# Two transfers of the attention stage issued four steps earlier in SyncE's program

## The chip, the core and the metric

The kernel runs on one core of a Trainium2 chip. The metric is the device time of one execution in microseconds (us), as the median of several runs. A core has five instruction streams that run on their own and meet only at semaphores: TensorE (PE, matrix multiplications), VectorE (DVE), ScalarE (ACT), GpSimd (POOL) and SyncE (SP), which in this kernel issues nearly all DMAs. Each stream is executed in its written order. A wait on a semaphore holds everything that is written behind it in the same stream.

## The reference, cut to what matters

The input is `x` of 8 sequences of 512 rows with 256 features (4096 rows). Three blocks are added to it in turn: a feed-forward, an attention, the same feed-forward again.

```
x = x + 0.5 * ffn(layernorm(x))
x = x + attn(layernorm(x))
x = x + 0.5 * ffn(layernorm(x))

attn: q, k, v = proj(W_q), proj(W_k), proj(W_v)        # 16 heads of 16
      scores = q @ k.T / sqrt(16), causal mask
      out = softmax(scores) @ v;  return out @ W_o.T
ffn:  shared swiglu (hidden 1024) + top-2 of 16 routed experts (hidden 256)
```

The change lies in the attention block, at the place where its results leave for the second feed-forward: the rows `x2` (after the residual) and their layer-normalised form `xn2`, which the second feed-forward reads.

## The kernel before

The attention (`attention`, L1589) works in chunks of 512 rows, one sequence each (`NB_` = 8), and in each chunk in 4 groups of 4 heads (`NG` = 4), so in 32 groups. All five streams unroll the same double loop, `for i in ROUNDS: for s in range(UN)`, with 11 steps `s` in a round `i`; `c, gr = i // NG, i % NG` are the chunk and the place in it. Each kind of work has a fixed place (i, s) in this grid, and it is this written order, stream by stream, that decides what stands behind what. There is no scheduler.

In round `i` PE computes the scores of group i+1 in row form (`score1`, L2184, L2188), from which DVE takes the row maxima (`maxima`, L2056). When all maxima of a group are there, PE transposes them (`turn_max`, L2215, step 2), DVE negates them into the tile `mT` (`shift`, L2065), and SP copies `mT` into two extra rows of the queries of the group with an 8 KB transfer: `lay_max`, L1789, also at step 2. Only then can PE compute the scores of group `i` again, transposed and with the maximum subtracted (`score2`, L2204). Score unit 0 of group `i` is at step 6 of round `i` (`LAG` = 6), and it waits for the transfer with

```
if n == 0:
    pe.wait_ge(max_ld[G % 2], 16 * (G // 2 + 1))
```

ACT takes the exponentials into `pT` (L1963), GpSimd sets the masked part to zero (L1879), and PE multiplies them by the values (`weigh`, L2258, step 8).

SP's other work in a round: at step 4 `lay_out` (L1761), nine transfers that lay the queries and keys of group i+3 out (`fa_qT<-at_hiT` and others); at step 10 `take_out`, which moves the output and the sums of a group (L1799 and L1800, `at_av`, `at_sums`); at steps 2 and 4 of every second round the reciprocals (L1807, L1814). Once per chunk there are also four transfers of 512 KB and more that belong to whole chunks: the load of a later chunk of x1 (L1749), the store of x2 (L1853, in the rounds with gr = 2, step 10), the store of the transposed rows (L1849), and the pair that the change touches: the store of `xn2` (L1857) and the load of the next residual rows into `xres` (`load_res`, L1752), both at step 3 of the round with gr = 0.

The pair may be issued when GpSimd has written all of `xn2` (`normed2`): it normalises at steps 6 to 9 of the round with gr = 3 (`normalize2`, L1889), four instructions of one 128-row tile each. The load also waits until the store of x2 from the same tile has landed (`x2_st`). `xres` is needed by DVE two rounds later, at gr = 2 (`residual`).

All of these transfers go through SP's one DMA queue and are carried by the same 16 DMA engines.

Of the kernel before, what the change touches and what calls it, by code (L numbers as in the profile page):

```python
# [1588 lines left out]
def attention(nc, z, g, dram, att):  # L1589
# [4 lines left out]
    NB_ = z.B  # L1594
# [26 lines left out]
    def max_of(i, s):  # L1621
        return ours(i, 0, TG) if s == AT_MAX else None

    def proj_of(i, s):
        return ours(i + AHEAD, 0, TG) if s == AT_PROJ else None
# [21 lines left out]
    def half_of(i):  # L1647
        c = ours(i // NG if i % NG == 3 else i // NG - 1, 0, NB_)
        return (c, i % NG % 3) if i % NG in (1, 3) and c is not None else None
# [10 lines left out]
    with ExitStack() as ctx:  # L1660
# [20 lines left out]
        xn2 = m.sb("xn2", [P, CT, D])  # L1681
# [42 lines left out]
        normed2 = m.sem("normed2")  # L1724
        x2_st = m.sem("x2_st")
        xn2_st = m.sem("xn2_st")
# [11 lines left out]
        def gone(kind, of):  # L1738

            i = AUX[kind, of]  # L1740
            return aux_free[i % RINGX], i // RINGX + 1

        def rows(ap, c):
            return ap[bass.ds(c * CHUNK, CHUNK), :].rearrange("(t p) d -> p t d", p=P)

        @block.sync
        def _(sp):
            def load_x1(c):
                sp.dma_start(x1[:, 1 - c % 2], rows(dram.x1, c)).then_inc(x1_ld[c % 2], 16)  # L1749

            def load_res(c):
                sp.dma_start(xres[:], rows(dram.x1, c)).then_inc(xr_ld, 16)  # L1752

            def lay_out(G):

                u, s = G % 2, G % KEEP
                hi, lo = hiT[:, u, :].bitcast(F32), loT[:, u, :].bitcast(F32)
                q, k = qT[:, s].bitcast(F32), kT[:, s].bitcast(F32)

                def put(dst, src):  # L1760
                    sp.dma_start(dst, src).then_inc(laid[s], 16)  # L1761

                def part(qp, kp, r):

                    if qp is not None:
                        put(q[32 * r:32 * r + 32, :, :], qp[0:HD, :])
                    if kp is not None:
                        for a in range(2):
                            to = 32 * r + DK * a
                            put(k[to:to + DK, a:HG:2, :], kp[HD + 32 * a:HD + 32 * a + 32, :])  # L1770

                if G >= KEEP:
                    sp.wait_ge(s2_done, (G - KEEP + 1) * UN)
                else:
                    sp.wait_ge(cleared, G + 1)
                sp.wait_ge(hi_done, G + 1)
                part(hi, hi, 0)
                if G >= AHEAD:
                    part(hi, None, 1)
                    part(None, hi, 2)  # L1780
                sp.wait_ge(*gone("proj", G))
                part(None, lo, 1)
                if G >= AHEAD:
                    part(lo, None, 2)

            def lay_max(G):

                sp.wait_ge(*gone("max", G))
                sp.dma_start(qT[ROWS:LAST_ROWS, G % KEEP, :, :].bitcast(F32),  # L1789
                             mT[0:HG * CT, G % 2, :].bitcast(F32)).then_inc(max_ld[G % 2], 16)  # L1790

            def take_out(G):

                c, gr = G // NG, G % NG
                sp.wait_ge(o_ev, G + 1)
                if c >= 1:
                    sp.wait_ge(scaled, 2 * (c - 1) + gr // 2 + 1)
                at, to = (gr % 2) * HD, (gr % 2) * HG * 8
                sp.dma_start(av[at:at + HD, gr // 2, :], oT[0:P:2, G % 2, :]).then_inc(o_ld[G % 2], 16)  # L1799
                sp.dma_start(sums[to:to + HG * 8, gr // 2, :], oT[1:P:2 * DK, G % 2, :]).then_inc(o_ld[G % 2], 16)  # L1800

            def send(c, k):

                sp.wait_ge(rc, 2 * c + k + 1)
                if c >= 1:
                    sp.wait_ge(scaled, 2 * (c - 1) + k + 1)
                sp.dma_start(dram.rec[k].rearrange("h (x n) -> (h x) n", x=8), turned[:, k, :]).then_inc(rec_out, 16)  # L1807

            def fetch(c, k):

                sp.wait_ge(rec_out, 16 * (2 * c + k + 1))
                if 2 * c + k > 0:
                    sp.wait_ge(scaled, 2 * c + k)
                sp.dma_start(rec[:],  # L1814
                             dram.rec[k].rearrange("h (o n) -> h o n", o=1).to_broadcast([H // KD, DK, CHUNK])
                             ).then_inc(rec_in, 16)


            for u in range(2):
                sp.sem_inc(x1_ld[u], 16)  # L1820
            sp.dma_start(wo[:], dram.W_o.rearrange("(k p) n -> p k n", p=P)).then_inc(wo_in, 16)
            load_res(0)
            sp.wait_ge(picked, 1)
            sp.dma_start(kT[ROWS:LAST_ROWS].bitcast(F32).rearrange("p s (g a) n -> p (s g) (a n)", a=2),
                         pick[:].rearrange("p (o a) n -> p o (a n)", o=1).to_broadcast([2, KEEP * HG // 2, 2 * CHUNK])
                         ).then_inc(ones_in, 16)

            for i in ROUNDS:
                c, gr = i // NG, i % NG
                for s in range(UN):  # L1830
                    if max_of(i, s) is not None:
                        lay_max(i)
                    if gr == 1 and s == 3 and 2 <= c + 3 < NB_:
                        sp.wait_ge(normed1, c + 2)
                        if c + 3 == 6:
                            sp.wait_ge(g.last_st, 32)
                        load_x1(c + 3)
                    if s == AT_SEND and half_of(i) is not None:
                        send(*half_of(i))
                    if s == AT_FETCH and half_of(i) is not None:  # L1840
                        fetch(*half_of(i))
                    if s == AT_PROJ and proj_of(i, s) is not None:
                        lay_out(proj_of(i, s))
                    if s == AT_WEIGH + 2 and 0 <= i - 1 < TG:
                        take_out(i - 1)
                    if gr == 1 and s == 10 and 0 <= c - 2 < NB_:
                        for k in range(KD):
                            sp.wait_ge(*gone("turn2", (c - 2, k)))
                        sp.dma_start(dram.xnT[:, :, bass.ds((c - 2) * CHUNK, CHUNK)], xnT2[:]).then_inc(xnT2_st, 16)  # L1849
                    if gr == 2 and s == 10 and 0 <= c - 1 < NB_:  # L1850
                        for u in range(2):
                            sp.wait_ge(*gone("out", (c - 1, u)))
                        sp.dma_start(rows(dram.x2, c - 1), xres[:]).then_inc(x2_st, 16)  # L1853

                    if gr == 0 and s == 3 and 0 <= c - 2 < NB_:
                        sp.wait_ge(normed2, c - 1)
                        sp.dma_start(rows(dram.xn, c - 2), xn2[:]).then_inc(xn2_st, 16)  # L1857
                    if gr == 0 and s == 3 and 1 <= c - 1 < NB_:
                        sp.wait_ge(x2_st, 16 * (c - 1))
                        sp.wait_ge(normed2, c - 1)  # L1860
                        load_res(c - 1)
            sp.wait_ge(x2_st, 16 * NB_)
            sp.wait_ge(xn2_st, 16 * NB_)
            sp.wait_ge(xnT2_st, 16 * NB_)
            sp.wait_ge(ones_in, 16)
# [514 lines left out]
```

## Time and profile before

| what | value |
|---|---|
| time, median of 3 runs | 1571.28 us (1568.19 to 1571.4) |
| profiled execution, its own time | 1568.19 us |
| its span | 1566.0 us |
| busy: PE, DVE, ACT, POOL | 1466.1, 960.9, 662.3, 594.4 us |
| mean granted clock of PE | 0.968 of full speed |

The attention stage lies between about 590 and 1050 us of the span. The page divides the span into 40 slices of 39 us and gives the busy share of each in tenths:

```profile
PE   4999999999989979999999999948999999999998
DVE  4678855555545657677677666316774455565566
PEclk9999999999999989999999999858999999999999
DMA  9696989535385953354555454224396344347841
```

A 9 stands for 90% or more. PEclk is the clock that was granted to PE, in tenths of full speed (2.4 GHz; the lower level is 1.2 GHz). In a timeline a row has the start, the duration, the engine, the line and the tiles as out<-in; SPq marks SP's issues of DMAs, whose duration is that of the issue alone and not of the transfer. In brackets stands how long the engine was idle before and what released it. A row of the view by stretches has the stretch, its length, the busy time of PE, PEld (weight loads), DVE, ACT and POOL with the number of instructions of each as (x...), and then PEclk, the DMA engines' mean busy share and the GB/s that they moved.

### The profile page before, as it was taken

Reading aid. Unit: us, or ns where it says so; the run is one execution under the profiler, and the core shown is the slowest. Engines: PE = TensorE matmul, PEld = TensorE weight load, DVE = VectorE, ACT = ScalarE, POOL = GpSimd, SP = SyncE. Lnnn points to the kernel's source line nnn. Section 1 sums busy time; section 2 is a strip of 40 time slices with the busy share of each in tenths; the row PEclk is TensorE's granted clock in tenths of the full one; section 3 lists DMA queues with packets and bytes.
Section 4 is the critical chain, followed back from the end, with each engine's and each line's share of the span. In section 5 each row is a group of like instructions: output and inputs, shape, how many; then the busy total and the mean of one; then the engine's idle time right before and its main releaser. Section 6 shows DMA issues by size and latency. Waiting matters only on the chain. (4 is left out here: it accounts for less than half of the span.)

```text
span 1566.0 us, 29057 instructions
## 1 busy us (share of the span) xinstructions
PE 1466.1 (94%) x8999; PEld 1195.1 (76%) x9032; DVE 960.9 (61%) x2015; ACT 662.3 (42%) x1338; POOL 594.4 (38%) x836
## 2 busy tenths in 40 slices
PE   4999999999989979999999999948999999999998
PEld 4888888888878766667766666537888888888887
DVE  4678855555545657677677666316774455565566
ACT  2334444343433535665665566514322333443332
POOL 4618830233323023464466444403487033333100
PEclk9999999999999989999999999858999999999999
DMA  9696989535385953354555454224396344347841
GB/s 316 249 365 227 347 318 353 190 107 183 106 293 169 333 150 93 90 130 117 141 135 128 118 127 121 80 96 144 129 343 227 111 145 127 123 153 249 284 143 54
DMA packets 176804, 286.32 MB, mean 183 GB/s; under 512 B 20754, under 2 KB 125714, under 8 KB 176418
## 3 DMA queue, kind: packets, MB, share of 16 engines
q1 hardware_dynamic: 134914, 206.83, 41.8%
q0 software_dynamic: 19104, 56.64, 9.8%
q10 hardware_dynamic: 22656, 21.11, 4.6%
q8 instruction: 81, 1.33, 0.3%
q14 instruction: 49, 0.40, 0.1%
HBM read 144.20 MB, written 110.36 MB: 163 GB/s over the span
## 5 line engine op out<-in xcount | busy, mean ns | idle before, releaser
L1408 PE MATMUL f_bank<-f_xparts,f_sw 128*128 128x512 f32 x1536 | 382.0, 398 | 12.4 <-DVE f_sw L1333 9.2
L1408 PEld LDWEIGHTS f_bank<-f_xparts,f_sw 128*128 128x128 f32 x1536 | 287.3, 193 | 69.0 <-issue 12.2
L963 POOL DMA_INDIRECT outputs_by_choice<-f_yr,f_home x160 | 153.4, 959 | 394.5 <-DVE f_yr L1359 338.4
L2056 DVE TENSOR_REDUCE at_mx<-at_ps 128x1 f32<-128x384 f32 (+3 forms) x352 | 213.9, 632 | 111.9 <-PE at_ps L2188 104.7
L1963 ACT ACTIVATE at_pT<-at_ps 128x512 f32<-128x512 f32 (+1 forms) x352 | 194.4, 559 | 71.6 <-PE at_ps L2204 62.7
L1879 POOL TENSOR_SCALAR_AFFINE_SELECT at_pT<-at_pT 128x128 f32<-128x128 f32 (+2 forms) x352 | 124.2, 361 | 221.1 <-ACT at_pT L1963 216.7
L931 POOL DMA_INDIRECT rows_by_slot<-f_xq,slot x128 | 145.2, 1134 | 111.5 <-DVEq L1152 73.2
L1250 DVE TENSOR_TENSOR f_hid<-f_sil,f_bank 128x512 f32<-128x512 f32 x128 | 87.9, 687 | 145.1 <-PE f_bank L1408 104.8
L2204 PE MATMUL at_ps<-fa_qT,fa_kT 98*128 98x256 f32 (+3 forms) x512 | 172.4, 390 | 4.6 <-DMA fa_qT<-at_mT 2.5
L1348 DVE TENSOR_TENSOR f_sil<-f_sil,f_bank 128x256 f32<-128x256 f32 x160 | 67.4, 421 | 163.0 <-ACT f_sil L1056 160.0
L1038 ACT CAST f_hparts<-f_hid 128x512 fp32r<-128x512 f32 x128 | 79.4, 620 | 201.6 <-DVE f_hid L1250 185.3
L1424 PE MATMUL f_bank<-f_sw,f_hparts 128*128 128x256 f32 x1024 | 147.2, 287 | 9.3 <-ACT f_hparts L1038 8.4
L2184 PE MATMUL at_ps<-fa_kT,fa_qT 96*128 96x512 f32 (+2 forms) x384 | 146.6, 398 | 9.8 <-DMA fa_kT<-at_loT 7.8
L1424 PEld LDWEIGHTS f_bank<-f_sw,f_hparts 128*128 128x128 f32 x1024 | 139.3, 192 | 19.4 <-ACT f_hparts L1038 9.6
L1034 ACT ACTIVATE f_sil<-f_bank 128x512 f32<-128x512 f32 x128 | 76.4, 597 | 155.0 <-PE f_bank L1408 137.0
L1056 ACT ACTIVATE f_sil<-f_bank 128x256 f32<-128x256 f32 x160 | 61.6, 385 | 172.6 <-PE f_bank L1496 172.6
L1266 DVE TENSOR_TENSOR f_hparts<-f_hid,f_hparts 128x512 fp32r<-128x512 f32 x128 | 88.3, 690 | 41.7 <-ACT f_hparts L1038 37.7
L1496 PE MATMUL f_bank<-f_ring,f_hparts 128*128 x320 | 100.7, 396 | 7.1 <-SPq L730 7.1
L2204 PEld LDWEIGHTS at_ps<-fa_qT,fa_kT 98*128 98x128 f32 x512 | 90.1, 202 | 9.5 <-ACT at_pT L1963 5.5
L1064 ACT CAST f_hparts<-f_bank 128x256 fp32r<-128x256 f32 x160 | 59.7, 373 | 84.0 <-PE f_bank L1472 72.7
L1496 PE MATMUL f_bank<-fa_whi,f_hparts 128*128 x320 | 94.8, 418 | 0.0
L1496 PE MATMUL f_bank<-f_whi,f_hparts 128*128 x320 | 93.9, 415 | 0.1
(231 smaller groups left out, 2511.7 us busy)
## 6 DMA issues: line engine op xcount, KB each, us to landing
f_ring<-weights_in_parts SPq DMA_DIRECT2D x32, 768.0 KB
weights_in_parts<-fa_whi SPq DMA_DIRECT2D x30, 768.0 KB, 8.4
f_rawx<-rows_by_slot ACTq DMA_DIRECT2D x152, 128.0 KB
f_whi<-weights_in_parts SPq DMA_DIRECT2D x16, 768.0 KB
fa_ew<-in_L_ffn_routed_w_dram SPq DMA_DIRECT2D x42, 256.0 KB, 5.1
rows_by_slot<-zero POOLq DMA_DIRECT2D x10, 1024.0 KB, 22.1
f_xq<-xn_rows POOLq DMA_DIRECT2D x32, 256.0 KB
fa_ew<-outputs_by_choice SPq DMA_DIRECT2D x8, 1024.0 KB, 10.3
```

The costliest lines, as they stand in the source:

```text
L931: nc.gpsimd.indirect_dma_start(dram.xs, bass.IndirectOffsetOnAxis(ap=g.slot[:, at:at + 1], axis=0), xq[:, h % 4, t, :], None).then_inc(sca ...
L963: nc.gpsimd.indirect_dma_start(dram.yk, bass.IndirectOffsetOnAxis(ap=home[:, i:i + 1], axis=0), yr[:, i % 4, :], None).then_inc(y_st[i % 4 ...
L1250: v.tensor_tensor(hid[:, j % 2], sil[:, j % 2, :], psB[j % 2][:, :], ALU.mult).then_inc(h_done, 1)
L1266: v.tensor_tensor(hparts[:, j % 2, 1], hid[:, j % 2], hparts[:, j % 2, 0], ALU.subtract).then_inc(h_lo, 1)
L1408: ins = pe.matmul(ps[j % 2][:, :], sw12[:, wp, k, w, j * P:(j + 1) * P], xparts[:, u, xp, k, :], start=(i == 0), stop=(i == 3 * KD - 1))
L1424: pe.matmul(psO[t], hparts[:, j % 2, 0, t * P:(t + 1) * P], sw3[:, wp, j, :], start=(j == 0 and wp == 0 and t % 2 == 0), stop=False, skip_ ...
L1496: ins = pe.matmul(rUp[r % 2][:, :], xsP[:, r % 2, xp, k * P:(k + 1) * P], w[:, bass.ds(base + k * 2 * RH, 2 * RH)], start=(n == 0), stop=( ...
L1879: p.affine_select(out=own, in_=own, compare_op=ALU.is_ge, fill=0.0, base=0, pattern=[[0, heads], [1, P]], channel_multiplier=-1).then_inc( ...
L1963: s_.activation(pT[:, i % SLOTS, 0:w], ps2[i % RING2][:, 0:w], ACT.Exp).then_inc(ex_done, 1)
L2056: v.tensor_reduce(own, ps1[i % RING1][:, 0:heads * w].rearrange("p (j a x) -> p j a x", a=min(heads, 2), x=w), AX.X, ALU.max).then_inc(mx_ ...
L2184: pe.matmul(ps[:, j * w:(j + each) * w], qT[0:ROWS, G % KEEP, (h + j) // 2, qi * P:w], kT[0:ROWS, G % KEEP, h + j:h + j + each, 0:w], star ...
L2204: ins = pe.matmul(ps[:, j * w:(j + 1) * w], kT[0:LAST_ROWS, G % KEEP, h + j, ki * P:(ki + 1) * P], qT[0:LAST_ROWS, G % KEEP, (h + j) // 2, ...
```

## The change

The pair moves from step 3 of the round with gr = 0 to step 10 of the round before (gr = 3), for the same chunk, with the same waits. Step 10 comes after the fourth normalisation on GpSimd (step 9) and behind `take_out` of the same step.

```
-                    if gr == 0 and s == 3 and 0 <= c - 2 < NB_:
-                        sp.wait_ge(normed2, c - 1)
-                        sp.dma_start(rows(dram.xn, c - 2), xn2[:]).then_inc(xn2_st, 16)
-                    if gr == 0 and s == 3 and 1 <= c - 1 < NB_:
-                        sp.wait_ge(x2_st, 16 * (c - 1))
-                        sp.wait_ge(normed2, c - 1)
-                        load_res(c - 1)
+                    if gr == 3 and s == 10 and 0 <= c - 1 < NB_:
+                        sp.wait_ge(normed2, c)
+                        sp.dma_start(rows(dram.xn, c - 1), xn2[:]).then_inc(xn2_st, 16)
+                    if gr == 3 and s == 10 and 1 <= c < NB_:
+                        sp.wait_ge(x2_st, 16 * c)
+                        sp.wait_ge(normed2, c)
+                        load_res(c)
```

On SP, at the border of two chunks, the difference of the two programs reads so (L1856 after the change is L1857 before; `at_mT` are the negated maxima, `at_xn` is xn2, `at_xres` the residual rows, `at_hiT` the part that `lay_out` spreads):

```order
 L1799 DMA at_av<-at_oT 64x512
 L1800 DMA at_sums<-at_oT 32x1x64
-L1789 DMA fa_qT<-at_mT 2x8x128
-L1857 DMA xn_rows<-at_xn 128x4x256
-L1752 DMA at_xres<-x_rows 128x4x256
+L1856 DMA xn_rows<-at_xn 128x4x256
+L1752 DMA at_xres<-x_rows 128x4x256
+L1789 DMA fa_qT<-at_mT 2x8x128
 L1761 DMA fa_qT<-at_hiT 32x2x512
 L1761 DMA fa_kT<-at_hiT 16x2x512 x2
```

The small transfer of the maxima stood ahead of the pair and now stands behind it; nothing else changes places. This piece occurs six times in the program.

PE's program is the same in both. At the same border, the last rows before, and in the end, the first matrix multiplication that needs the maxima (the L2204 of 128x512, `fa_qT` being the queries with the maxima in them):

```order
L2204 MATMUL at_ps_1<-fa_qT,fa_kT 128x256 x2
L2269 MATMUL at_psX<-ident,fa_xn 128x128 x4
L2184 MATMUL at_ps_2<-fa_kT,fa_qT 128x384
L2188 MATMUL at_ps_2<-at_maskq,at_identb 128x128
L2204 MATMUL at_ps_0<-fa_qT,fa_kT 128x256 x2
L2229 MATMUL at_psX<-fa_xnT,fa_wqk 128x512 x6
L2184 MATMUL at_ps_0<-fa_kT,fa_qT 128x384
L2188 MATMUL at_ps_0<-at_maskq,at_identb 128x128
L2204 MATMUL at_ps_1<-fa_qT,fa_kT 128x128 x4
L2184 MATMUL at_ps_1<-fa_kT,fa_qT 128x384
L2188 MATMUL at_ps_1<-at_maskq,at_identb 128x128
L2204 MATMUL at_ps_0<-fa_qT,fa_kT 128x512
```

The rows ahead of the last belong to the group before or to the next group's maxima and do not need the small transfer; the transposition L2215 whose result becomes the small transfer stands three rows ahead of this piece. Nothing moved.

In the last rounds there are no new groups and so no maxima to transfer. SP's program there, before the change:

```order
L1799 DMA at_av<-at_oT 64x512
L1800 DMA at_sums<-at_oT 32x1x64
L1857 DMA xn_rows<-at_xn 128x4x256
L1752 DMA at_xres<-x_rows 128x4x256
L1799 DMA at_av<-at_oT 64x512
L1800 DMA at_sums<-at_oT 32x1x64
```

After the change the same rows stand in the same order: between the old and the new place of the pair SP has nothing else to issue there.

## Rows read from the trace of the kernel before

**Rows 1.** Busy time by engine, attention stage: us, then busy (x count), PEclk, DMA, GB/s.

```profile
640.00:1000.00 360.00, 356.79 (x2574) 243.86 (x2593) 247.70 (x506) 219.33 (x406) 171.03 (x368) 1.00 0.47 121
```

**Rows 2.** PE's waits, 640 to 1003 us: total us, times, longest.

```profile
PE at_ps L2204 <- DMA fa_qT<-at_mT: 1.1, 2, 0.9
```

**Rows 3.** SP's issues where the change is, in order of time: start, us.

```profile
803.39 0.61 SPq L1800 DMA_DIRECT2D at_sums<-at_oT  x1
...
804.26 0.70 SPq L1789 DMA_DIRECT2D fa_qT<-at_mT  x1
...
805.01 0.41 SPq L1857 DMA_DIRECT2D xn_rows<-at_xn  x1
...
805.52 0.45 SPq L1752 DMA_DIRECT2D at_xres<-x_rows  x1
...
806.67 0.58 SPq L1761 DMA_DIRECT2D fa_qT<-at_hiT  x1
```

**Rows 4.** The engines beside it: last normalisation, negated maxima, their first use.

```profile
800.83 1.22 POOL L1889 TENSOR_SCALAR at_xn<-at_xres,fa_mv,fa_rstd 128x256 f32<-128x256 f32 x1
...
803.97 0.27 DVE L2065 TENSOR_SCALAR at_mT<-at_psX 16x128 fp32r<-16x128 f32 x1
...
806.75 0.48 PE L2204 MATMUL at_ps<-fa_qT,fa_kT 98*128 98x512 f32 x1
```

**Rows 5.** Issue of the sums and first use of the maxima, three other chunks.

```profile
697.37 0.61 SPq L1800 DMA_DIRECT2D at_sums<-at_oT  x1
...
701.31 0.48 PE L2204 MATMUL at_ps<-fa_qT,fa_kT 98*128 98x512 f32 x1
...
749.77 0.61 SPq L1800 DMA_DIRECT2D at_sums<-at_oT  x1
...
754.01 0.48 PE L2204 MATMUL at_ps<-fa_qT,fa_kT 98*128 98x512 f32 x1
...
909.43 0.61 SPq L1800 DMA_DIRECT2D at_sums<-at_oT  x1
...
912.35 0.48 PE L2204 MATMUL at_ps<-fa_qT,fa_kT 98*128 98x512 f32 x1
```

**Rows 6.** Issue and use of the maxima with nothing large near; a use that waited.

```profile
792.83 0.71 SPq L1789 DMA_DIRECT2D fa_qT<-at_mT  x1
...
794.85 0.50 PE L2204 MATMUL at_ps<-fa_qT,fa_kT 98*128 98x512 f32 x1
...
635.53 0.68 SPq L1789 DMA_DIRECT2D fa_qT<-at_mT  x1
...
637.54 0.50 PE L2204 MATMUL at_ps<-fa_qT,fa_kT 98*128 98x512 f32 x1 [0.91 <-DMA fa_qT<-at_mT]
```

**Rows 7.** Rates while the pair of 512 KB is moved; columns as rows 1.

```profile
805.95:807.50 1.55, 1.55 (x12) 1.17 (x12) 1.27 (x3) 1.41 (x3) 0.06 (x1) 1.00 0.99 307
...
807.50:809.00 1.50, 1.50 (x13) 0.99 (x16) 1.32 (x3) 1.49 (x4) 1.11 (x3) 1.00 0.88 202
...
809.00:809.70 0.70, 0.70 (x10) 0.14 (x5) 0.70 (x2) 0.51 (x1) 0.02 (x1) 1.00 1.05 372
```

**Rows 8.** DMA issues and us to landing: store at 805.01, layout at 806.67, layout at 728.9.

```profile
xn_rows<-at_xn SPq DMA_DIRECT2D x1, 512.0 KB, 3.4
...
fa_qT<-at_hiT SPq DMA_DIRECT2D x1, 128.0 KB, 4.7
...
fa_qT<-at_hiT SPq DMA_DIRECT2D x1, 128.0 KB, 2.7
```

**Rows 9.** Short stops and granted clock; two spans between issues of the maxima.

```profile
636.00:638.50 2.50, 1.59 (x10) 1.02 (x9) 2.08 (x5) 1.02 (x2) 0.63 (x1) 1.00 0.04 10
...
638.50:642.00 3.50, 3.50 (x20) 1.02 (x22) 1.26 (x2) 1.36 (x3) 0.88 (x3) 0.51 0.52 120
...
975.50:978.00 2.50, 1.26 (x8) 0.94 (x8) 2.38 (x6) 1.08 (x2) 1.15 (x3) 1.00 0.01 3
...
635.53:648.37 12.84, 11.93 (x81) 7.06 (x82) 7.89 (x15) 6.74 (x13) 3.29 (x10) 0.87 0.42 96
...
792.83:804.26 11.43, 11.43 (x86) 7.46 (x85) 7.96 (x15) 7.77 (x15) 8.96 (x16) 1.00 0.45 104
```

## Prediction

> **What bounds the kernel now.** I read the page's slices first: TensorE (PE) is busy nearly throughout, so the question is what the changed stage, the attention, waits for. From 640 to 1000 us PE is busy 356.8 of 360.0 us at the full clock (2.4 GHz) [rows 1]. There is almost no slack in this stage: a microsecond in which PE stands still is a microsecond of the kernel. The waits of PE name one DMA as the thing that it waits for in these 360 us: the negated row maxima, `fa_qT<-at_mT`, an 8 KB transfer, 1.1 us in two waits [rows 2]. So the stage runs with that small transfer arriving just in time, and the change is to the queue that issues it.
>
> At the point of the change SyncE (SP) issues, in this order, the sums, the maxima, the store of xn2, the load of the residual, and then the layout of the next group [rows 3]. The releasers stand in rows 4: DVE finishes mT at 804.24, SP issues the maxima at 804.26, and PE uses them at 806.75, 2.49 us later, without a recorded wait. How much of that is needed? Where nothing large lies near and PE is ready early, PE starts 2.02 us after the issue (792.83 to 794.85), and 2.01 us where it demonstrably waited (635.53 to 637.54) [rows 6]. So 2.02 us is the transfer's own latency and the spare time here is under half a microsecond.
>
> **The change part by part.** No transfer, wait or byte is added. Two DMAs of 512 KB each, the store L1857 and the load L1752, move ahead of the maxima, seven times as a pair and once, in the last chunk, the store alone. Six of them have a maxima transfer behind them (before the groups 8, 12, 16, 20, 24, 28); the seventh and the lone store fall in the tail, where the order on SP stays as it is, and I cost them at nothing: the same SP instruction still waits for the same normalisation.
>
> *The waits that move along.* SP now asks for normed2 before it issues the maxima. GpSimd ends the last normalisation at 800.83 + 1.22 = 802.05 and SP has finished issuing the sums at 803.39 + 0.61 = 804.00 [rows 3, 4], so the wait is over by 1.95 us and costs nothing; the wait for the x2 store asks for one issued a group earlier, also nothing. If GpSimd were late by more than that, the maxima and then PE would be late by the excess.
>
> *SP's own time.* The pair takes from 805.01 to 805.52 + 0.45 = 805.97, about 1.0 us with the gap [rows 3]. From 804.00 the maxima can be issued at about 805.1 instead of 804.26. By itself this puts the first use at 805.1 + 2.02 = 807.1 against 806.75: 0.35 us.
>
> *The queue behind the pair.* This is the large term. All three transfers go through SP's one DMA queue. In the trace of before, with the store issued at 805.01, the DMA engines move 307 GB/s from 805.95 to 807.5, 202 to 809 and 372 to 809.7 [rows 7]: 0.48 + 0.30 + 0.26 = 1.04 MB, the pair's 1.05 MB, done about 4.7 us after the store's issue. What SP issued next, the 128 KB layout at 806.67, landed 4.7 us later; the same DMA with nothing large ahead of it lands in 2.7 us [rows 8]. So what is issued behind the pair does wait for it. The maxima now stand there. From the last byte to the semaphore the store of 512 KB alone shows some 0.6 us more (moved in about 2.7 us at these rates, landed in 3.4 [rows 7, 8]). PE therefore has its maxima 4.7 + 0.6 = 5.3 us after the store's issue, and the store's issue comes 0.1 us after the end of the sums' issue.
>
> Bounds of this term: below, the maxima are not held at all, 1.0 + 2.02 = 3.0 us after the store's issue; above, they land no sooner than the layout did, 806.67 + 4.7 = 811.37, or 6.3 us after it. I take 5.3, nearer the upper row, since the layout carried 128 KB of its own and more layout beside it.
>
> Time that PE has, from the end of the sums' issue to the first L2204 that uses the maxima: 806.75 - 804.00 = 2.75 [rows 3, 4]; at the other places 701.31 - 697.98 = 3.33, 754.01 - 750.38 = 3.63, 912.35 - 910.04 = 2.31 [rows 5]. The two places that are not shown (at 857 and 962) repeat the first, and I count 2.75 for them. Sum over six: 3.33 + 3.63 + 2.31 + 3 x 2.75 = 17.5 us. Needed: 6 x (0.1 + 5.3) = 32.4 us. PE stands still 32.4 - 17.5 = 14.9 us, in six stops of 1.8 to 3.1 us. With the ends of the bounds: 1.9 us (the four tighter places alone) and 6 x 6.4 - 17.5 = 20.9 us.
>
> The Trainium skill, "DMA: Bandwidth & Descriptors", section "Anatomy of one DMA — SWDGE (gpsimd) path", gives a DMA on GpSimd's path as 2.0 us plus bytes over 436 GB/s; for 1.06 MB that is an estimate of 4.4 us where I take 5.3. By it the stops would sum to 9.5 us. The measured rates here are lower (202 GB/s while the load is read), so the rows decide.
>
> *The clock.* Around the short stop at 637 PE was busy 1.59 of 2.50 us, and from 638.5 on the granted clock is the lower level, 1.2 GHz, for nearly all of 3.5 us; around 976 PE was busy only 1.26 of 2.50 us and the clock stayed at 2.4 GHz [rows 9]. A stop of about 1 us thus sometimes brings the clock down. The new ones are two to three times as long, so I expect it nearly every time. Price: from one issue of the maxima to the next, at the same point of a chunk's cycle, it took 12.84 us with the drop and 11.43 without [rows 9], with the same 2.0 us from issue to use in both [rows 6]; so 1.4 us a drop, six of them 8.4 us. Bounds: none (0), or two stretches at the lower level for a stop (16.9).
>
> The Trainium skill, "TensorE: Matmul & The Clock Gate", section "HAM oscillation — how this bites in real kernels", says that waits for DMA which recur in a loop can throw PE back to the lower clock each time and that every return costs again. The trace of before has both outcomes [rows 9]. By that rule the 8.4 us belong in the sum; a reading by stops alone would leave them out.
>
> *What it gives back.* The layout of group G+3 no longer stands behind the pair; PE shows no wait for it in this stage (its only DMA wait is for the maxima [rows 2]), so this is worth nothing. PE has 3.2 us idle in all of 360 [rows 1], so little can be made up later either; that is also the most a gain could come to.
>
> **Sum.** 14.9 + 8.4 = +23.3 us. The profiled execution took 1568.19 us (span 1566.0), the median of the runs is 1571.28; on the median this is 1594.6, and I say 1594.
>
> **Rivals.**
> - *The stops come, the clock holds.* +14.9 us, 1586. For it: the stop at 976 left the clock alone. Against it: the new stops are longer.
> - *Not slower: the small transfer slips past.* It has so few rows (2x8x128) that it may use few DMA engines, whose share of the pair may be done early, or be served between the pair's pieces. Then only SP's 1.0 us counts: it decides from the point where issue plus 2.02 us passes the use, +1.9 us at four places and nothing at two: 1573, no measurable change. For it: mean rates say nothing of single engines. Against it: the layout's 4.7 us against 2.7. The Trainium skill, "DMA: Bandwidth & Descriptors", section "Queues, rings and completion order", says that completion is not FIFO per issuing engine but that descriptors start in ring order; the first half speaks for this rival, the second against it.
> - *Longer still.* The maxima land with the layout's lateness and the clock stays low for two stretches: 20.9 + 16.9 = +38 us, 1609.
> - *Faster.* Removing the pair from ahead of the layout uncovers a gain that no wait shows; at most the 3.2 us of idle time: 1568.
>
> **How the numbers follow.** Forecast 0.55; stops without clock 0.23; small transfer free 0.13; longer still 0.06; faster 0.03. The forecast's own range, by the spread of the landing (5.0 to 5.7 us) and of four to eight drops, is 1589 to 1601. The range of all reaches down through the second case to 1580 and up to 1602. About 0.2%, or 3 us, is what a measurement of this kernel can tell from no change: the third case lies within it nearly always. Slower 0.86, same 0.10, faster 0.04.
>
> **What would show it.** Right: in each of six places PE waits 1.8 to 3.1 us for `fa_qT<-at_mT`, some 13 to 17 us in all, each mostly followed by a stretch at 1.2 GHz, and the attention stage grows by the whole difference. The issue of the maxima follows the load by under 0.1 us at five of the six places. Wrong: no DMA wait on PE at these places (the small transfer was not held), waits without drops of the clock, or a wait of SP for GpSimd's normalisation ahead of the pair. A longer tail or second feed-forward would mean that I looked at the wrong stage.

## The result and the profile after

The changed kernel takes 1592.09 us (median of 4 runs, 1590.19 to 1601.67) against 1569.74 us (4 runs, 1566.07 to 1571.4) for the kernel before: 22.4 us more. The ratio is 1.0158 with a 95% interval of 1.012 to 1.0198. Measured again later beside other runs of before it was 1.0161 (1.0115 to 1.0206), with 27.4 us between the medians (1592.76 and 1565.38). It is slower, as forecast (+23.3 us, 1594).

First the page of the changed kernel, to be laid beside the page of before: the busy times of the engines and the granted clock in 40 slices.

```profile
span 1581.5 us, 29090 instructions
...
PE 1472.6 (93%) x9032; PEld 1197.0 (76%) x9032; DVE 962.9 (61%) x2015; ACT 663.3 (42%) x1338; POOL 597.8 (38%) x836
...
PEclk9999999999999989999999999866999999999999
```

The page alone hides the cause: busy times grow by a few us and the clock's digits hardly differ, since a round of the attention (one pass of the outer loop, 11 to 15 us) is shorter than a slice. The same stretch of the attention as in [rows 1], with the same columns, says where the time went:

```profile
640.00:1000.00 360.00, 343.45 (x2413) 232.81 (x2406) 234.71 (x476) 206.60 (x382) 163.95 (x346) 0.96 0.46 117
```

PE's waits over it, as in [rows 2] (us in total, times, longest):

```profile
PE at_ps L2203 <- DMA fa_qT<-at_mT: 15.6, 6, 3.1
```

In the same 360 us PE now does 2413 instructions instead of 2574, is idle for 16.6 us instead of 3.2, and its mean clock is 0.96 instead of 1.00. The one DMA that it waited for before, twice, it now waits for six times, 15.6 us in all. (L2203 is L2204 of before: the changed program is one line shorter.)

The timeline at one of the six places, which answers to [rows 3, 4] (start, duration, engine):

```profile
807.86 0.61 SPq L1800 DMA_DIRECT2D at_sums<-at_oT  x1
...
808.51 0.44 SPq L1856 DMA_DIRECT2D xn_rows<-at_xn  x1
808.53 0.27 DVE L2064 TENSOR_SCALAR at_mT<-at_psX 16x128 fp32r<-16x128 f32 x1
...
809.04 0.46 SPq L1752 DMA_DIRECT2D at_xres<-x_rows  x1
809.55 0.95 SPq L1789 DMA_DIRECT2D fa_qT<-at_mT  x1
...
814.17 0.50 PE L2203 MATMUL at_ps<-fa_qT,fa_kT 98*128 98x512 f32 x1 [2.65 <-DMA fa_qT<-at_mT]
```

The maxima are ready at 808.80 and are issued at 809.55, directly behind the load, and PE uses them 4.62 us after their issue instead of 2.49. And the clock behind this place, by stretches (columns as in [rows 1]):

```profile
812.00:815.10 3.10, 0.93 (x4) 0.59 (x5) 0.50 (x2) 0.39 (x1) 0.64 (x1) 1.00 0.88 249
815.17:818.50 3.33, 3.33 (x16) 1.60 (x18) 1.83 (x3) 1.92 (x4) 0.88 (x3) 0.50 0.47 112
```

After 3.1 us in which PE was busy for 0.93, the granted clock is 0.50 (1.2 GHz) while PE has work all the time.

The length of a round is the best measure of both together: from one transposition of the maxima on PE (L2215; L2214 in the changed kernel) to the next. Of 31 rounds in the attention, those outside the six places agree within 0.3 us in the two traces, but for the ones named below.

| round of group | 8 | 12 | 16 | 20 | 24 | 28 | sum | more than before |
|---|---|---|---|---|---|---|---|---|
| before | 12.77 | 12.77 | 12.79 | 12.79 | 12.75 | 12.06 | 75.93 | |
| changed | 15.20 | 16.74 | 17.24 | 17.55 | 17.09 | 17.84 | 101.66 | 25.7 |
| changed, second trace | 16.39 | 16.51 | 17.50 | 17.55 | 17.31 | 16.86 | 102.12 | 26.2 |

The other rounds: two of gr = 1 became 1.5 and 1.4 us longer (a drop of the clock there, see the end), and the round of group 29 became 1.8 us shorter, since PE waits in it before and not after. One round at the start, before the pair moves for the first time, was 2.2 us longer in the trace of before.

### The profile page after: what moved, and what is told of

It is laid out like the page before. It is cut to its first block and busy times, and to the rows that moved or that the text cites. A ratio compares the mean times of both kernels' runs of the same rounds, so it can differ in the third digit from the quotient of the medians.

```text
span 1581.5 us, 29090 instructions
## 1 busy us (share of the span) xinstructions
PE 1472.6 (93%) x9032; PEld 1197.0 (76%) x9032; DVE 962.9 (61%) x2015; ACT 663.3 (42%) x1338; POOL 597.8 (38%) x836
## 5 line engine op out<-in xcount | busy, mean ns | idle before, releaser
L2203 PE MATMUL at_ps<-fa_qT,fa_kT 98*128 98x256 f32 (+3 forms) x512 | 176.1, 397 | 19.1 <-DMA fa_qT<-at_mT 16.9
L2203 PEld LDWEIGHTS at_ps<-fa_qT,fa_kT 98*128 98x128 f32 x512 | 91.9, 206 | 24.8 <-DMA fa_qT<-at_mT 18.6
```

Source lines behind the costliest of these rows:

```text
L2203: ins = pe.matmul(ps[:, j * w:(j + 1) * w], kT[0:LAST_ROWS, G % KEEP, h + j, ki * P:(ki + 1) * P], qT[0:LAST_ROWS, G % KEEP, (h + j) // 2, ...
```

## The experiments

The theories: *queue order* (the maxima wait in SP's queue for what SP issued before them; the stop costs its length and, behind it, the clock) against *SP's own issue time*, *a fixed cost per transfer*, *shared DMA engines* (whoever issues the pair, the engines are busy), and *stops alone* (no share of the clock).

**Each half of the pair alone.** Only the store moves, or only the load; the other stays at its old place.

```diff
 # e1_store_only, against the changed kernel
-                    if gr == 3 and s == 10 and 1 <= c < NB_:
-                        sp.wait_ge(x2_st, 16 * c)
-                        sp.wait_ge(normed2, c)
-                        load_res(c)
+                    if gr == 0 and s == 3 and 1 <= c - 1 < NB_:
+                        sp.wait_ge(x2_st, 16 * (c - 1))
+                        sp.wait_ge(normed2, c - 1)
+                        load_res(c - 1)
```

Expected of the store alone: 

> Only the store of xn2 moves to the earlier place; the load of the residual stays where it was. Queue order (whatever SP issued before the maxima is moved first): 512 KB stand ahead, landing 3.4 us after the issue as in the kernel before, so the first use comes 3.5 us after the sums' issue instead of 2.3 to 3.6: stops of 0 to 1.2 us, about 3.6 us in all, one to three drops of the clock at 1.8 us, +4 to +9 us against before. SP's own issue time alone: 0.5 us plus 2.02 us is inside the time that PE has at five of six places, below +0.5 us.

Expected of the load alone: 

> Only the load of the residual moves to the earlier place, the store stays. Queue order: a load of 512 KB landed 3.9 to 4.8 us after its issue in the kernel before, so the first use comes about 4.5 us after the sums' issue: stops of 0.9 to 2.2 us, 9.5 us in all, four drops of the clock at 1.8 us, +10 to +17 us, clearly more than the store alone. If only bytes counted, the load would cost the same as the store. SP's own issue time alone: below +0.5 us.

Measured: the store alone 1564.98 us beside 1564.42 for before, ratio 1.001 (0.9993 to 1.0028); the load alone 1572.45, ratio 1.0065 (1.0041 to 1.0089). One place of each, first the store alone, then the load alone (start, duration of the issue):

```profile
856.90 0.44 SPq L1856 DMA_DIRECT2D xn_rows<-at_xn  x1
857.38 0.68 SPq L1789 DMA_DIRECT2D fa_qT<-at_mT  x1
...
860.09 0.50 PE L2203 MATMUL at_ps<-fa_qT,fa_kT 98*128 98x512 f32 x1
```

```profile
855.86 0.38 SPq L1752 DMA_DIRECT2D at_xres<-x_rows  x1
856.28 0.70 SPq L1789 DMA_DIRECT2D fa_qT<-at_mT  x1
...
859.87 0.50 PE L2203 MATMUL at_ps<-fa_qT,fa_kT 98*128 98x512 f32 x1 [1.04 <-DMA fa_qT<-at_mT]
```

Behind the store the maxima are used 3.19 us after its issue, behind the load 4.01 us after its; over the places where PE waited it is 3.2 to 3.3 and 3.7 to 4.0. The six rounds grow by 2.8 and 5.5 us, and the clock does not fall behind any of the twelve stops, none of which is over 1.3 us. The pair together costs 25.7 us, three times the two halves: the first half is absorbed by the time that PE has, and the clock fell behind stops of 1.9 us and more, at eleven of the twelve places in the two traces of the changed kernel. I had the store's arrival about right (3.5) but its price too high (+4 to +9 us; measured nothing). The load's arrival came earlier than the 4.5 us that I had, and its price, +10 to +17 us, was met at the lower end at most: 8.0 us between the medians, 6.4 to 13.9 by the interval. SP's issue time cannot explain the load: it is as long as the store's.

**Two small stores in place of the pair.** The kernel before, and at the new place two stores of 32 KB to a scratch tensor.

```diff
+                    if gr == 3 and s == 10 and 1 <= c < NB_:
+                        for u in range(2):
+                            sp.dma_start(dram.probe[bass.ds((2 * c + u) * P, P), :], g.zero[:, 0:64]
+                                         ).then_inc(probe_st, 16)
```

> The kernel before, with two small stores (32 KB each, from a tile of zeros to a scratch tensor of their own) issued at the place to which the change moved the pair. They take SP the same time to issue and add about the same fixed latency, but hardly any bytes. Queue order: 64 KB take under 0.3 us; the first use is at most 0.4 us later at the four tight places, 0 to +2 us against before. If a fixed cost for each transfer ahead held the maxima (2 us for each), stops of 2 us and more, +12 us or more.

Measured: 1568.19 beside 1566.57 us, ratio 1.0006 (0.9982 to 1.0031). At five of the six places PE shows a wait of 0.2 to 0.5 us for the maxima, and uses them 2.0 to 2.1 us after their issue, as with nothing ahead. The six rounds grow by 3.0 us. So a transfer ahead has no fixed cost of the order of 2 us; SP's issue time is real, and at 3 us for all six places (I had put it at 1.9) below what the timed runs can tell.

**The pair directly behind the maxima.** In the kernel before, the pair's step 3 becomes step 2.

```diff
-                    if gr == 0 and s == 3 and 0 <= c - 2 < NB_:
+                    if gr == 0 and s == 2 and 0 <= c - 2 < NB_:
```

> The pair stands at step 2, directly behind the maxima instead of directly ahead of them: 13 steps of distance are reduced to one exchange with the maxima. Queue order: no stops, within 0.2% of before. If the early transfer itself did the damage (its traffic beside PE's work, or its collision with the outputs of the group), it would be slower than before by some us, since it starts at almost the same time as in the changed kernel.

Measured: 1564.95 beside 1564.42 us, ratio 1.0002 (0.9983 to 1.0021); the six rounds sum to 75.87 us, as before. The edit changed nothing: SP has nothing to do between the two steps, the pair stood directly behind the maxima already, and SP's program is instruction for instruction that of before. So this run tests no theory, and its expectation was wrong that the pair would start almost as early as in the changed kernel. It is one more measurement of before. What it repeats is that the pair, issued 0.75 us behind the maxima as in [rows 3], does not hold them.

**The maxima on another queue.** The pair stays where the change put it; at the six places ScalarE issues the maxima.

```diff
+                    if i % NG == 0 and s == 3 and 2 * NG <= i < TG:
+                        act.wait_ge(*gone("max", i))
+                        s_.dma_start(qT[ROWS:LAST_ROWS, i % KEEP, :, :].bitcast(F32),
+                                     mT[0:HG * CT, i % 2, :].bitcast(F32)).then_inc(max_ld[i % 2], 16)
```

> The changed kernel with the pair on SP as it is; only the transfer of the maxima, at the six places, is issued by ScalarE on its own DMA queue (step 3), with almost the same point in time. Queue order: the maxima are alone in their queue and are used 2.0 to 2.5 us after their issue, the stops shrink to under 1 us and the kernel comes to +2 to +8 us against before (ScalarE loses 0.7 us a place for the issue). Shared engines: the use comes 3.5 us or more after the issue, as in e3, and the kernel stays at +12 us or more.

Measured: 1569.5 beside 1565.38 us, ratio 1.0018 (0.9998 to 1.0038). The loss is all but gone. Two places of its timeline, one without and one with a stop:

```profile
748.73 0.44 SPq L1856 DMA_DIRECT2D xn_rows<-at_xn  x1
749.27 1.64 SPq L1752 DMA_DIRECT2D at_xres<-x_rows  x1
749.85 0.66 ACTq L2032 DMA_DIRECT2D fa_qT<-at_mT  x1
...
752.33 0.48 PE L2207 MATMUL at_ps<-fa_qT,fa_kT 98*128 98x512 f32 x1
...
963.81 0.44 SPq L1856 DMA_DIRECT2D xn_rows<-at_xn  x1
964.26 0.65 ACTq L2032 DMA_DIRECT2D fa_qT<-at_mT  x1
964.35 0.45 SPq L1752 DMA_DIRECT2D at_xres<-x_rows  x1
...
968.96 0.50 PE L2207 MATMUL at_ps<-fa_qT,fa_kT 98*128 98x512 f32 x1 [2.25 <-DMA fa_qT<-at_mT]
```

At 749.85 the maxima are issued 1.1 us behind the store and are used 2.48 us later without a wait; at another place they take 4.70 us on their own queue. Over the six it is 2.5 us three times, 3.4 and 3.5, and 4.7.

The time is what queue order forecast, but the run does not show that the queue is the cause, since ScalarE also issues the maxima earlier than SP could: 0.03 us after they are ready, where SP in the changed kernel took 0.7 to 1.6 us, and at every place before the load has been fully issued. The trace's records of single DMA packets tell what passed what; the maxima are 16 packets of 512 bytes, the pair 1024 of 1 KB. Before the first packet of the maxima, 475 to 494 of the pair's packets had started at four places, about the store's 512; none at the place where ScalarE was ahead of the pair; and 706 at the slowest. With the store alone ahead of them in SP's queue (e1_store_only) it was 476 to 499. So at the four places the queue of their own let the maxima go ahead of the load, which SP had not finished issuing, but not ahead of the store.

**The pair on ScalarE's queue.** The maxima stay on SP; ScalarE waits for the normalisation and issues the pair at the new place.

```diff
+                    if gr == 3 and s == 10 and 0 <= c - 1 < NB_:
+                        act.wait_ge(normed2, c)
+                        s_.dma_start(rows(dram.xn, c - 1), xn2[:]).then_inc(xn2_st, 16)
+                    if gr == 3 and s == 10 and 1 <= c < NB_:
+                        act.wait_ge(x2_st, 16 * c)
+                        s_.dma_start(xres[:], rows(dram.x1, c)).then_inc(xr_ld, 16)
```

> The pair stays at the earlier place, but ScalarE issues it on its own DMA queue; the maxima stay on SP's. Queue order: the maxima are no longer behind the pair in their queue; no stops over 0.5 us on PE, 0 to +3 us against before. Shared engines (the 16 DMA engines are busy with the pair whoever issued it): the same stops as in the changed kernel, 15 us, and +20 to +25 us.

Measured: 1579.63 beside 1564.42 us, ratio 1.0102 (1.0067 to 1.0137): neither figure. The waits of PE and of ScalarE in the attention tell why:

```profile
PE at_ps L2203 <- ACT at_pT L1955: 8.6, 6, 1.6
PE at_ps L2203 <- DMA fa_qT<-at_mT: 3.6, 5, 1.2
...
ACT at_pT L1955 <- issue: 11.5, 6, 2.1
```

ScalarE loses 11.5 us in six waits ahead of an exponential, while it waits for the normalisation and issues two DMAs, and PE waits for that exponential: 8.6 us. The six rounds of gr = 3 grow by 10.0 us. The maxima cost only 2.7 us of the 3.6 at the six places, because here the store is issued 2.5 to 3.2 us ahead of them, where it was 1.0 us at four places of the changed kernel. How they fare on a queue without the pair, at the place of the timeline above:

```profile
808.06 0.42 ACTq L2026 DMA_DIRECT2D xn_rows<-at_xn  x1
808.51 0.58 ACTq L2029 DMA_DIRECT2D at_xres<-x_rows  x1
...
811.22 0.70 SPq L1789 DMA_DIRECT2D fa_qT<-at_mT  x1
...
814.64 0.51 PE L2203 MATMUL at_ps<-fa_qT,fa_kT 98*128 98x512 f32 x1 [0.41 <-DMA fa_qT<-at_mT]
```

Where PE waited for them, they took 3.4 to 4.3 us from issue to use, against 2.0 alone. When they were issued, 208 to 529 of the pair's 1024 packets had started; when their own first packet started, it was 938 to 1010; in the two traces of the changed kernel it was 885 to 1019. So behind a pair that is on its way the small transfer waits for nearly all of it, on the same queue or on another. What holds it is that the pair was issued ahead of it; that it must be the same queue, no run shows.

**PE kept busy in the stop.** The changed kernel with useless matrix multiplications of 512 columns ahead of the first use of the maxima, at the six places: `FILL = 6`, then `FILL = 10`.

```diff
+                if n == 0 and G % NG == 0 and G >= 2 * NG:
+                    pe.wait_ge(ex_done, i - RING2 + 1)
+                    for _ in range(FILL):
+                        pe.matmul(ps[:, 0:CHUNK], kT[0:ROWS, (G + 1) % KEEP, 0, 0:P],
+                                  qT[0:ROWS, (G + 1) % KEEP, 0, :], start=True, stop=True, skip_group_check=True)
                 if n == 0:
                     pe.wait_ge(max_ld[G % 2], 16 * (G // 2 + 1))
```

> The changed kernel, with six matrix multiplications of 512 columns without use written on PE ahead of the first use of the maxima at the six places (about 2 us each, into a bank that is overwritten next). Clock theory (a third or more of the loss is the lower clock after each stop): the stops from the maxima's issue to the use stay as long as before, 15.6 us in all with the filler in them, the clock no longer drops behind them, and the kernel is 8 to 12 us faster than the changed one, +12 to +16 us against before. If the stops alone were the loss: as the changed kernel, +22 us, or more for the filler.

Measured with six: 1592.59 beside 1566.57 us, ratio 1.0144 (1.0092 to 1.0197); no gain. The filler took 1.6 us, PE stood idle behind it for another 0.6 to 2.5 us, and the clock fell behind four of the six places (the expectation of the next run says five, which is wrong). A stretch of it, around one place:

```profile
813.00:817.00 4.00, 1.59 (x8) 0.99 (x7) 1.06 (x3) 0.49 (x1) 0.64 (x1) 1.00 0.99 266
817.00:820.40 3.40, 3.36 (x11) 2.32 (x11) 0.71 (x2) 1.77 (x3) 0.59 (x2) 0.50 0.53 116
```

This settled nothing: the stop was only half filled. So the same with ten:

> As e5_filler with ten useless matrix multiplications instead of six (about 2.7 us at the full clock, so that hardly any idle time is left in the stop). In e5 PE still stood idle for 0.6 to 2.5 us behind the filler and the clock fell at five of the six places. Clock theory: with PE busy through the stop the clock stays up, and the round behind each place is as long as the stop alone makes it: +3.0 to +3.5 us for a round against before instead of +4 to +5, in all 5 to 8 us less than e5. If the clock falls in spite of a busy PE (other work than the filler decides, or the drop has nothing to do with the stop), as e5 or slower, +26 us.

Measured with ten: 1583.16 beside 1565.38 us, ratio 1.0119 (1.0071 to 1.0168), 9.6 us less than the changed kernel in the same comparison (1592.76). The round at the same place as in the timeline above, and its busy time over the 360 us:

```profile
805.47:821.48 16.01, 15.31 (x107) 10.70 (x106) 9.81 (x18) 9.03 (x18) 4.45 (x13) 1.00 0.55 146
...
640.00:1000.00 360.00, 356.42 (x2526) 246.32 (x2544) 238.36 (x481) 211.08 (x390) 166.78 (x353) 0.99 0.47 118
```

The clock stays at the upper level through the whole round (1.00) and behind all six places. The six rounds grow by 17.1 us instead of the 26.2 of the second trace: 9.1 us of the loss are the clock's, 1.5 us a place.

**Both kernels again.** For the scatter between executions.

> The kernel before, unchanged, for a second trace. Both theories: ratio 1.00. What it tells: whether the 4.6 us wait of PE near 1210 us with its drop of the clock, which the first trace of before has and the one of the changed kernel has not, belongs to every execution of before, and how much the clock's drops outside the six places differ from one execution to the next.

> The changed kernel, unchanged, for a second trace. The first profiled execution of it was 6 to 9 us faster than its timed runs and its second feed-forward 7 us shorter than that of the kernel before. If that is scatter between executions, the second trace shows the attention stage longer by 24 to 27 us again and the rest as long as before within the usual scatter, +22 to +26 us in the timed runs. If the change shortens the second feed-forward, it is 7 us shorter again.

Measured: before again 0.9998 (0.9975 to 1.0022), the changed kernel again 1.0161. The first trace of the changed kernel was a short one (1583.81 us in its own time, 8.3 below the median). From the last transposition of the maxima to the end, as the view by stretches has it, before (two traces) and changed (two traces) took 565.6, 564.5, 558.1 and 566.1 us. The 7 us that the second feed-forward seemed to gain are scatter.

## Why the prediction held, step by step

**What bounds the kernel.** Held. PE has no slack in the attention, and the maxima are the one transfer that arrives just in time; every experiment that delayed them showed it.

**The waits that move along.** Held. SP's waits over the attention name no wait for GpSimd's normalisation in the changed kernel; the maxima's issue follows the end of the load's issue by 0.04 to 0.05 us at all six places (I had said five).

**SP's own time.** Held in kind; 0.35 us a place is near what the two small stores showed (3.0 us for six places, 0.5 each).

**The queue behind the pair.** That the maxima wait for the pair held; that SP's one queue makes them wait was argued and is not shown, since they wait as well on another queue. Two sizes were off. The first use came 5.58 to 6.03 us after the store's issue, 5.8 in the mean, where I had 4.7 + 0.6 = 5.3. The bytes were right: the last packet of the maxima ended 4.6 to 5.1 us after the store's issue, 4.8 in the mean. The term that was too small is the 0.6 us from there to the use, which measured 0.8 to 1.3, 1.0 in the mean. The 4.7 was in part luck: the 1.04 MB read from [rows 7] hold 0.05 MB of the layout, and the pair's own last packet ended at 810.54 there, 5.5 us after the store's issue. At two places SP's issue of the load itself took 1.8 and 1.7 us instead of 0.45:

```profile
694.74 0.43 SPq L1856 DMA_DIRECT2D xn_rows<-at_xn  x1
695.29 1.81 SPq L1752 DMA_DIRECT2D at_xres<-x_rows  x1
697.14 0.71 SPq L1789 DMA_DIRECT2D fa_qT<-at_mT  x1
...
700.42 0.50 PE L2203 MATMUL at_ps<-fa_qT,fa_kT 98*128 98x512 f32 x1 [2.20 <-DMA fa_qT<-at_mT]
```

The maxima are issued 1.3 us later there and yet used no later (5.68 us after the store): they arrive with the pair and not a fixed time after their own issue. The recorded stops are 15.6 us where I had 14.9. At this same place, where no drop of the clock followed, the round grew by 2.43 us for a recorded stop of 2.20, so a stop costs about 0.23 us more than its record (0.18 to 0.23 at five places with the load alone, where the clock held too); with that I estimate the stops at 15.6 + 6 x 0.23 = 16.9 us.

By the Trainium skill, "DMA: Bandwidth & Descriptors", section "Queues, rings and completion order", descriptors start in ring order within a queue. Both traces of the changed kernel agree: the packets of the maxima start when 885 to 1019 of the pair's 1024 have started. They do not tell the ring from the engines, because on a ring without the pair it was 938 to 1010. The estimate by the formula of the same page of the Trainium skill, section "Anatomy of one DMA — SWDGE (gpsimd) path", 4.4 us for the pair, was 1.4 us too low.

**The clock.** Held. Behind five of six stops the clock fell, at one of them for twice as long; in the second trace behind all six. The six rounds grew by 25.7 us, of which 16.9 are stops: 8.8 us for the clock in that trace, 9.4 by the same sum in the second, 9.1 between the filled and the unfilled kernel, 8.4 forecast. The price of a drop is 1.5 to 1.6 us, where I had read 1.4 from the one short drop of before.

**What it gives back.** Missed in part, in both directions: the round of group 29 became 1.8 us shorter, and two rounds of gr = 1 longer by 2.9 together. They nearly cancel. Over the rounds that the pair touches this makes 25.7 + 2.9 - 1.8 = 26.8 us, against 22.4 between the medians, an interval of 18.8 to 31.1 (1.2 to 1.98% of 1569.74) and 27.4 between the later medians. That my sum of 23.3 came within 1 us of the first figure is luck: its stops were 2.0 us too low by the estimate above, the clock 0.4 too low, and the rounds outside the six places were not in it.

**The rivals.** That the clock holds: refuted by the filled kernel. That the small transfer slips past: refuted by its 4.5 to 5.1 us where the pair's issue was not held up. Longer still, and faster: neither occurred.

## What to carry to other kernels

On a saturated engine, look for the small transfer that arrives just in time, and for what is issued just ahead of it: a bulk transfer with no deadline belongs behind it, even if its data are ready earlier. The price is not linear in the bytes moved ahead, since the first are hidden in the spare time and the last also bring PE's clock down, so a stop of 2.6 us costs over 4. Another engine's queue helped here as far as it let the small transfer be issued before the load; it did not let it pass what was already on its way. And do not issue the bulk transfer from an engine whose stream must then wait for its data.

## What the runs showed of the hardware that was not expected

- The granted clock also falls where PE waits for nothing. In the changed kernel, in a round of gr = 1 with the 16 small multiplications of the router (128x16) in it, two adjacent stretches:

```profile
774.20:777.60 3.40, 3.40 (x38) 2.76 (x31) 0.92 (x2) 1.18 (x2) 0.29 (x1) 1.00 0.80 150
777.63:781.04 3.41, 3.41 (x13) 2.32 (x12) 2.76 (x5) 1.47 (x3) 0.95 (x3) 0.50 0.64 211
```

  PE is recorded as busy throughout, and then has half the clock. It happened in one to three rounds of that kind in seven traces (both of the changed kernel among them, at the same two chunks) and costs 1.1 to 1.5 us each. None of the three traces with SP's order of before has such a drop with a busy PE, which points to the change, but how it would do this is not shown.
- Whether an idle PE loses the clock is not settled by its idle time alone: stops of 1.9 to 3.1 us did it at eleven of twelve places in the two traces of the changed kernel, stops up to 1.3 us at none of twelve with half the pair. But a wait of 0.91 us at the same place of the program (the use of the maxima in the round of group 29) left the clock alone in one trace of before and was followed by half the clock in the other.
- SP's issue of a DMA can itself be held up (0.45 us as a rule, 1.4 to 1.9 us for the load directly behind the store, at two of the six places in both traces of the changed kernel), and holds everything behind it in SP's stream.
- A small transfer on a queue of its own is not free of the others: 3.4 to 4.3 us from issue to use with 1 MB on its way on another queue, against 2.0 alone.
